# Second group norm of a triangle-update kernel: sums by block inside the mix, factors in three pieces, SyncE issues the stores of x1, two p2 units turned inside the mix

### What is the reference?

```python
def _gn(v, G=32, eps=1e-05):           # mean and variance of each group over image rows and channels
    B_, H_, W_, C_ = v.shape
    g = v.reshape(B_, H_, W_, G, C_ // G)
    m = jnp.mean(g, axis=(1, 2, 4), keepdims=True)
    s = jnp.var(g, axis=(1, 2, 4), keepdims=True)
    return ((g - m) / jnp.sqrt(s + eps)).reshape(v.shape)

# layer 0: 4x4 windows of shifted pixels, a 16x16 product with fc_w, + fc_b, put back
x = x + _L0_conv_ref(_gn(x), fc_w, fc_b)

# layer 1: z1 = _gn(x), z2 and z3 are inputs (1, 64, 256, 256)
a, b_, c = _ln(z1.T), _ln(z2.T), _ln(z3.T)              # layer norms over 64 channels
z12 = _lin(a, l1) * sigmoid(_lin(a, g1));  z13 = _lin(a, l2) * sigmoid(_lin(a, g2))
p2  = _lin(b_, l3) * sigmoid(_lin(b_, g3)); p3 = _lin(c, l4) * sigmoid(_lin(c, g4))
t1 = jnp.einsum('bikc,bkjc->bijc', p2, z12)
t2 = jnp.einsum('bikc,bjkc->bjic', p3, z13)
z = sigmoid(_lin(a, g5)) * _lin(_ln(t1 + t2), l5)
x = x + elu(z).T
```

### What does the change do?

- The sums of the second norm are taken by pairs of window blocks inside the mix, after slots 21 (four of the eight blocks), 28 (two) and 31 (two). Deviations are taken from each block's own mean; the difference of the block means from the group mean is added in three small operations of 8 columns after the first small product. The two small products now write to bank 4.
- The factors are made in three pieces, for block 0, blocks 1 to 3, and blocks 4 to 7, the last after the gate of unit 23; GpSimd waits for as many pieces as its unit needs.
- SyncE, not ScalarE, issues the 32 stores of x1, in one program with the loads of z2.
- Units 16 and 17 of p2 are turned in slots 28 and 29 (before in 30 and 31), and the first of the remaining p2 products takes banks 6 and 7, so that it waits for slot 29 and no longer for slot 30.
- Four quarters of the statistics of chunk 4 of z2 stood between the steps of the first norm; they stand now ahead of slots 0, 1 and 2 of the mix. Three matmuls of the seven that keep the clock before the mix are gone.

```diff
@@ -281,6 +281,9 @@
         MIX_STATS = {GN_STATS + 1: 13, GN_STATS + 2: 20, GN_STATS + 3: MIXSLOTS - 5}
+
+        SUMS_AT = {21: (2, 2), MIXSLOTS - 4: (0, 1), MIXSLOTS - 1: (1, 1)}
+        NORM_PIECES = ((0, 1), (1, WB // 2), (WB // 2, WB))
         BY_DVE = [UNITS_SET + e for e in (6, 7)]
@@ -320,6 +323,12 @@
             return len([u for u in range(unit + 1) if by_pool(u) == by_pool(unit)])
+        def norms_of(unit):
+
+            if set_of(unit) == Z13:
+                return len(NORM_PIECES)
+            return 1 if chunk_of(unit) % CHUNKS_SET < CHUNKS_SET // (WB // 2) else 2
+
         def scaled(eng, unit):
@@ -331,7 +340,7 @@
             if g < SLOT0[Z12]:
-                return (2 + 2 * (g % 2)) * BANK, g - 1
+                return ((2, 4) if g < UNITS_SET // 2 else (6, 2))[g % 2] * BANK, g - 1
             first = max(s for s in SLOT0.values() if s <= g)
@@ -443,8 +452,20 @@
                     load(("x", k))
-                for n in range(4, CHUNKS_SET):
-                    load(n)
+                load(GN_STATS)
+                for n, k in enumerate(MIX_ORDER):
+                    if n == 3:
+                        load(GN_STATS + 1)
+                        load(GN_STATS + 2)
+                    if n == 9:
+                        load(GN_STATS + 3)
+                    wb, h0 = k // PER_WB, k % PER_WB * MIX_H
+                    to_cols, to_rows = xr[k][:, 0:CHUNK // 2], xr[k][:, CHUNK // 2:CHUNK]
+                    stored = st_S if k in X_S else st_A if k in X_A else st_Z if k in X_Z else st_B
+                    sp.wait_ge(x1_r, 2 * n + 2)
+                    sp.dma_start(x1_cols[:, (wb * ROWWIN + h0) * C:(wb * ROWWIN + h0 + MIX_H) * C], to_cols).then_inc(stored, 16)
+                    sp.dma_start(view(x1_rows, (h0 // 2 * WB // 2 + wb) * TILE, [[WB // 2 * TILE, MIX_H // 2], [1, TILE]]),
+                                 view(to_rows, 0, [[TILE, MIX_H // 2], [1, TILE]])).then_inc(stored, 16)
                 sp.wait_ge(st_A, 32 * len(X_A))
@@ -489,7 +510,7 @@
                         else:
-                            pool.wait_ge(norm_3 if s == P3 else norm_r, 1)
+                            pool.wait_ge(*((norm_3, 1) if s == P3 else (norm_r, norms_of(unit))))
                         loaded(pool, n)
@@ -676,7 +697,7 @@
                 group_mean(gq[:, 0:WB], WB, 2)
-                keep_clock(7, 7)
+                keep_clock(4, 7)
                 pe.wait_ge(gn_in, 3)
@@ -695,10 +716,10 @@
                     ins.then_inc(mixed, 1)
-                    if MIXSLOTS - 10 <= m < MIXSLOTS - 2:
+                    if MIXSLOTS - 10 <= m < MIXSLOTS - 4:
                         keep_clock(2, 0)
-                    if m >= MIXSLOTS - 2:
-                        turn(half + m - MIXSLOTS + 2)
+                    if MIXSLOTS - 4 <= m < MIXSLOTS - 2:
+                        turn(half + m - MIXSLOTS + 4)
                 pe.wait_ge(x1_r, MIXSLOTS - 2)
@@ -706,12 +727,13 @@
                     if u < half + 2:
-                        pe.wait_ge(x1_r, MIXSLOTS - 1 + u - half)
+                        pe.wait_ge(x1_r, MIXSLOTS - 2 + u - half)
                     project(u)
                     if u == half:
-                        group_mean(gq[:, 0:WB], 3 * WB, 4)
-                    if u == half + 2:
-                        group_mean(gq[:, 0:WB], 4 * WB, 5)
+                        pe.wait_ge(x1_r, MIXSLOTS)
+                        group_mean(gq[:, 0:WB], 3 * WB, 4, small_bank_2)
+                    if u == half + 1:
+                        group_mean(gq[:, 7 * WB:8 * WB], 4 * WB, 5, small_bank_2)
                 for e in range(2, 8):
@@ -848,12 +870,11 @@
                 act.activation(gq[:, 2 * WB:3 * WB], gq[:, 2 * WB:3 * WB], ACT.Sqrt).then_inc(gn_root, 1)
-                root(GN_STATS)
                 act.wait_ge(bias_r, 1)
                 for m in range(MIXSLOTS):
                     k, part = MIX_ORDER[m // 2], m % 2
-                    wb, h0 = k // PER_WB, k % PER_WB * MIX_H
+                    wb = k // PER_WB
                     to_cols, to_rows = xr[k][:, 0:CHUNK // 2], xr[k][:, CHUNK // 2:CHUNK]
@@ -864,13 +885,8 @@
                     ins.then_inc(x1_r, 1)
-                    if part == 1:
-                        stored = st_S if k in X_S else st_A if k in X_A else st_Z if k in X_Z else st_B
-                        act.wait_ge(x1_r, m + 1)
-                        act.dma_start(x1_cols[:, (wb * ROWWIN + h0) * C:(wb * ROWWIN + h0 + MIX_H) * C], to_cols
-                                      ).then_inc(stored, 16)
-                        act.dma_start(view(x1_rows, (h0 // 2 * WB // 2 + wb) * TILE, [[WB // 2 * TILE, MIX_H // 2], [1, TILE]]),
-                                      view(to_rows, 0, [[TILE, MIX_H // 2], [1, TILE]])).then_inc(stored, 16)
+                    if m == 3:
+                        root(GN_STATS)
                     for n in MIX_STATS:
@@ -878,8 +894,8 @@
                                 act.activation(spare[:, 0:1], eps, ACT.Sigmoid)
-                    if m >= MIXSLOTS - 2:
-                        copy_turned(half + m - MIXSLOTS + 2)
+                    if MIXSLOTS - 4 <= m < MIXSLOTS - 2:
+                        copy_turned(half + m - MIXSLOTS + 4)
                 for u in range(half, UNITS_SET):
@@ -1083,17 +1099,14 @@
                 dve.wait_ge(gn_in, 1)
-                p_stats(GN_STATS, [0, 1])
                 dve.wait_ge(gn_mm, 1)
                 link(dve.tensor_copy(gm, bank[small_bank][:, 0:WB]))
                 link(dve.tensor_tensor(q, view(x_mv, 0, [[2, WB]]), gm, ALU.subtract))
                 link(dve.tensor_tensor(q, q, q, ALU.mult))
                 dve.tensor_tensor(q, q, view(x_mv, 1, [[2, WB]]), ALU.add).then_inc(gn_in, 1)
                 rs, sm = gq[:, 2 * WB:3 * WB], gq[:, WB:2 * WB]
-                p_stats(GN_STATS, [2])
                 dve.wait_ge(gn_mm, 2)
                 dve.tensor_scalar(rs, bank[small_bank][:, WB:2 * WB], EPS, None, ALU.add).then_inc(gn_var, 1)
-                p_stats(GN_STATS, [3])
                 dve.wait_ge(gn_root, 1)
@@ -1109,8 +1122,40 @@
                 dve.memset(view(others, 2, others.ap[1:]), 0.0)
+                m_mean, m_var = gq[:, 0:WB], gq[:, 6 * WB:7 * WB]
+
+                def window_sums(wb, n):
+
+                    def both(x, at, step, dims):
+                        return view(x, at + wb * step, [[WB // 2 * step, 2], [step, n], *dims])
+
+                    mean_w, sum_w, var_w = (both(x, 0, 1, []) for x in (m_mean, s1, m_var))
+                    mean_h = both(m_mean, 0, 1, [[0, ROWWIN]])
+                    mu_w, t_w = (both(x, 0, ROWWIN, [[1, ROWWIN]]) for x in (mu, t_a))
+                    fill = [[3 * SLOT_H, n * ROWWIN // SLOT_H], [3, 2]]
+                    filled = 3 * ((WB // 2 + wb) * ROWWIN + SLOT_H - 2) + 1
+                    link(dve.tensor_copy(view(m_tuples, filled, fill), view(m_tuples, filled - 3 * 2, fill)))
+                    link(dve.tensor_tensor(mu_w, both(m_tuples, 1, 3 * ROWWIN, [[3, ROWWIN]]),
+                                           both(bias_x, 0, 1, [[0, ROWWIN]]), ALU.add))
+                    link(dve.tensor_reduce(sum_w, mu_w, AXIS.X, ALU.add))
+                    ins = dve.tensor_scalar(mean_w, sum_w, 1.0 / ROWWIN, None, ALU.mult)
+                    if wb == MIX_ORDER[-1] // PER_WB:
+                        ins.then_inc(gn_in, 1)
+                        dve.wait_ge(gn_in, 4)
+                    else:
+                        link(ins)
+                    link(dve.tensor_tensor(t_w, mu_w, mean_h, ALU.subtract))
+                    link(dve.tensor_tensor(t_w, t_w, t_w, ALU.mult))
+                    link(dve.scalar_tensor_tensor(t_w, both(m_tuples, 2, 3 * ROWWIN, [[3, ROWWIN]]), 1.0 / C, t_w,
+                                                  ALU.mult, ALU.add))
+                    link(dve.tensor_reduce(sum_w, t_w, AXIS.X, ALU.add))
+                    link(dve.tensor_scalar(var_w, sum_w, 1.0 / ROWWIN, None, ALU.mult))
+
+                s1 = gq[:, 5 * WB:6 * WB]
                 for m in range(MIXSLOTS):
                     k, part = MIX_ORDER[m // 2], m % 2
+                    if m < 3:
+                        p_stats(GN_STATS, ([0, 1], [2], [3])[m])
                     dve.wait_ge(mixed, m + 1)
@@ -1119,42 +1164,45 @@
                     ins.then_inc(m_bn, 1)
-                    if m == 1:
+                    if m == 5:
                         p_norm_of(GN_STATS)
                     for n, last in MIX_STATS.items():
                         if last - 4 < m <= last:
                             p_stats(n, [m - last + 3])
                         if m == last + 2:
                             p_norm_of(n)
-                dve.wait_ge(m_bn, MIXSLOTS)
-                dve.wait_ge(st_Z, 32 * len(X_Z))
+                    if m in SUMS_AT:
+                        dve.wait_ge(m_bn, m + 1)
+                        dve.wait_ge(st_Z, 32 * len(X_Z))
```

(48 more changed lines are left out.)

### Where does the old version spend its time?

How to read it: one execution, slowest core, us unless ns; L and a number is a source line. 1 busy time by engine, 2 the same in 40 slices (tenths; PEclk the granted TensorE clock), 3 DMA queues, 4 the chain that set the end, 5 groups by cost and what they waited for, 6 DMA issues and landing times.

```text
span 462.8 us, 10445 instructions; the slowest of 8 cores (452.3 to 462.8 us)
## 1 busy us (share of the span) xinstructions
PE 397.0 (86%) x3860; PEld 318.8 (69%) x3860; DVE 373.4 (81%) x940; ACT 278.1 (60%) x579; POOL 289.9 (63%) x247
## 2 busy tenths in 40 slices
PE   0687669996989697989999899999999998997993
PEld 0265458432345576767878689988888888997892
DVE  2989998876989444567776999279999997699795
ACT  0145754564667565677767635487777776234794
POOL 0699793520643737779980049049999990793596
PEclk9999899997999887999999999999999999999998
DMA  7999993399999545566795761055444522804885
GB/s 224 330 344 343 343 334 99 107 219 345 309 255 303 167 121 174 183 203 230 212 290 145 256 231 76 1 183 185 183 185 183 184 93 61 215 1 140 191 282 207
DMA packets 48745, 94.17 MB, mean 203 GB/s; under 512 B 18740, under 2 KB 35510, under 8 KB 41016
## 3 DMA queue, kind: packets, MB, share of 16 engines
q1 hardware_dynamic: 27448, 72.54, 49.3%
q10 hardware_dynamic: 21248, 20.97, 14.5%
HBM read 68.34 MB, written 25.17 MB: 202 GB/s over the span
## 4 chain that ended last, share of the span: by engine, by line
PE 55%; DVE 10%; ACT 8%; POOL 6%; issue 4%; ACTq 3%; DMA 2%; POOLq 0%; DVEq 0%
PE ps L619 17%; PE ps L644 12%; PE ps L634 7%; PE ps L603 6%; DVE arena L959 5%; PE ps L593 5%; PE ps L696 5%; ACTq L872 2%; DMA sg_d<-arena 2%; ACT arena L864 2%; POOL arena L566 2%; ACT arena L861 2%; POOL arena L504 1%; PE ps L762 1%; ACT arena L792 1%
## 5 line engine op out<-in xcount | busy, mean ns | idle before, releaser
L495 POOL TENSOR_TENSOR arena<-arena 128x512 f32<-128x512 f32 x126 | 158.0, 1274 | 126.9 <-DVE arena L977 67.9
L619 PE MATMUL ps<-arena 64*128 64x128 f32 x1536 | 115.2, 290 | 1.7 <-ACT arena L792 0.8
L619 PEld LDWEIGHTS ps<-arena 64*128 64x128 f32 x1536 | 99.2, 194 | 8.4 <-issue 5.9
L800 ACT ACTIVATE arena<-ps 128x512 f32<-128x512 f32 x96 | 57.4, 598 | 49.8 <-PE ps L619 23.9
L792 ACT ACTIVATE arena<-ps 128x512 f32<-128x512 f32 x128 | 76.0, 597 | 4.1 <-PE ps L593 2.3
L1010 DVE TENSOR_TENSOR arena<-arena 128x512 f32<-128x512 f32 x73 | 72.3, 1001 | 0.1
L1025 DVE TENSOR_TENSOR arena<-ps,arena 128x512 f32<-128x512 f32 x76 | 51.6, 682 | 25.1 <-ACT arena L800 25.1
L696 PE MATMUL ps<-arena 128*128 128x512 f32 x128 | 61.5, 622 | 7.5 <-ACT arena L864 7.2
L959 DVE BATCH_NORM_STATS2 arena<-arena 128x6 f32<-128x128 f32 x256 | 53.6, 280 | 11.9 <-DMA arena<-z 11.8
L593 PE MATMUL ps<-arena 128*128 128x128 f32 x256 | 44.6, 303 | 21.0 <-ACT arena L792 19.3
L498 POOL TENSOR_TENSOR arena<-arena 128x512 f32<-128x512 f32 x55 | 59.8, 1087 | 4.3
(11 more groups left out here) (126 smaller groups left out, 478.1 us busy)
## 6 DMA issues: line engine op xcount, KB each, us to landing
arena<-z SPq DMA_DIRECT2D x24, 1024.0 KB, 7.3
arena<-x SPq DMA_DIRECT2D x16, 1024.0 KB, 20.8
x_cols<-arena ACTq DMA_DIRECT2D x16, 512.0 KB, 5.0
x_rows<-arena ACTq DMA_DIRECT2D x16, 512.0 KB, 6.4
arena<-x_cols SPq DMA_DIRECT2D x8, 1024.0 KB, 6.8
arena<-x_rows SPq DMA_DIRECT2D x8, 1024.0 KB, 5.4
sg_d<-arena ACTq DMA_DIRECT2D x16, 256.0 KB, 6.3
arena<-x_cols SPq DMA_DIRECT2D x16, 256.0 KB, 7.0
```

The source lines that it names most:

```text
L495: pool.tensor_tensor(x, x, factor_ap(unit, shift_p, shift_3, shift_x), ALU.add).then_inc(shifted, 1)
L619: ins = pe.matmul(o, x, w, start=True, stop=True)
L800: act.activation(dst, src, ACT.Sigmoid).then_inc(sig, 1)
```

### What were the times without the change?

| what | us |
|---|---|
| median of 3 runs | 464.13 |
| the profiled execution | 464.58 |
| its span on the slowest core (core 4; the 8 cores: 452.3 to 462.8) | 462.8 |
| TensorE matmul busy | 397.0 (86%) |
| VectorE busy | 373.4 (81%) |
| ScalarE busy | 278.1 (60%) |
| GpSimd busy | 289.9 (63%) |

### What did the forecast say?

The prediction took VectorE to set the mix's pace. The mix would end 1 to 2 us later, but the first gate 6 to 7 us earlier: 464.1 - 6 = 458.2 us, range 452 to 464.

### What happened to the run time?

New time over old: 1.0091, so slower.

The changed kernel takes 468.0 us (median; 467.28 to 470.21) against 464.19 us of the kernel before (460.93 to 467.64), 12 runs each: a ratio of 1.0091, 95% interval 1.0067 to 1.0116. It is slower by 0.9%. The profiled execution took 470.21 us; its slowest core is core 1, with a span of 468.4 us.

The account below looks back on a forecast made before the run.

Parts of the forecast that it names:

- VectorE paces the mix: In the mix: between 80 and 155 us VectorE waits 5.5 us for TensorE, 4.3 us for z2, and works the rest.
- VectorE's waits take in most of the added work: In the mix: waits of 9.8 us absorb most of about 3.5 us statistics and 6 us sums; end 1 to 2 us later.
- The second sums are over before the first product's answer comes: Behind the mix: remaining first sums take about 1 us, and second sums finish before the small product's answer.
- The first gate comes 6 to 7 us sooner: In p2 behind the mix: VectorE's first gate runs at about 169 to 170 us instead of 176.28.
- Of the slow clock part stays: In p2 behind the mix: part of TensorE's slow clock (0.57 for 8 us) stays, since TensorE still waits for sums.
- ScalarE's issuing of the stores is mostly hidden: In the mix: removing ScalarE's store issue is mostly hidden, as the long middle issue coincides with VectorE's remaining z2 wait.
- The danger named for the other side: In the mix: stores and z2 loads in one SyncE program delay chunks; 8 us later, about 466 us; slower over 1%: 0.07.
- The units of p2 behind the gate move along, and later loads of x1 cost nothing: After the gate: 11 p2 units move along; x1 loads start about when they did, costing nothing; z12 read 15 us later.

### Why was the prediction wrong?

The measured outcome is a slowdown of 0.9%; a gain of 1.3%, to 458.2 us, was forecast (464.1 less 6 is 458.1). **The main cause: the change puts the second small product of the second norm one p2 unit earlier in TensorE's program, ahead of the data it needs, and TensorE stands in front of it for 3.8 us and then runs part of p2 at the lower clock.** With the product alone put back behind unit 18, all else as changed, the kernel goes from 1.0091 of the time before to 0.9935. These two ratios were taken on different chips; in the profiles the stretch from the first norm to z12 falls from 124.4 to 118.4 us, which bears them out. What made the data late is GpSimd: it normalizes p2's last units during the sums. With that work moved away, and the product left where the change puts it, the ratio is 1.001. The mix, 3.7 us longer, is the second part.

- *VectorE paces the mix: right.* The change adds about 9.7 us of work to it (6.2 of sums, 3.5 of statistics); with the 6.2 us of sums moved behind the mix, it fell by 5.8 us, from 78.1 to 72.3.
- *VectorE's waits take in most of the added work, so the mix ends 1 to 2 us later: wrong in size.* It ends 3.7 us longer after the first norm (78.1 against 74.4, medians of the cores). VectorE's waits on the slowest core went from 9.8 to 5.4 us, so they took in 4.4 us; the one for the chunk of z2 was still 3.5 us (4.3 before). In this kernel the sums are dearer inside the mix than behind it: with all of them behind, the ratio is 1.0031 and not 1.0091.
- *The second sums are over before the first product's answer comes: wrong.* The answer came 2.9 us behind the mix and the sums ended at 5.8 us. The first sums that are left were put at about 1 us and took 1.5. In the second sums, the subtraction, the square and the fused addition over 128 columns took 1.09, 1.09 and 1.02 us, as GpSimd was at work on SBUF; the same three take 0.29, 0.29 and 0.32 us inside the mix, where it was idle. Two correcting operations of 8 columns took 0.99 and 1.19 us. The input of the second product was ready 8.3 us behind the mix; with GpSimd out of the way, 4.1 us, and then the second sums were indeed over 0.1 us before the answer. The kernel before shows the same stretching (its first addition over 512 columns took 1.66 us beside GpSimd, a later one 0.69 us without), but there it could hardly be seen: TensorE had two units to do between the products, and waited 0 to 1.5 us.
- *The first gate comes 6 to 7 us sooner: wrong, and this step turned the sign.* It comes 21.2 us behind the mix, as against 20.3. The forecast followed VectorE's chain and did not reckon with the product's new place in TensorE's program. ScalarE takes the square root behind unit 19's copies, so the gate hangs on when TensorE reaches unit 19, and that hangs on how long it stands at the small product. With the product one unit later the stretch is 17.2 us and the next one, to z12, 22.6: 3.1 and 2.4 us less than in the kernel before, 5.5 us in all. That is the gain the forecast had in mind, and the longer mix (78.5 against 74.4) takes most of it.
- *Of the slow clock part stays: it grew.* Between 150 and 205 us the time at the lower level went from 9.9 to 13.2 us. With the product one unit later it is 3.3 us, with GpSimd out of the sums 4.9 us. What the clock costs apart from the wait was not separated: with all sums behind the mix it was low for about 17 us, and that kernel was still faster than the changed one.
- *ScalarE's issuing of the stores is mostly hidden, so its removal brings little: not settled.* With the stores given back to ScalarE, the ratio rose from 1.0091 to 1.0194, on another chip, which speaks for a gain of up to 1% from SyncE's issuing; the stretches from the first norm to z12 were 124.2 and 124.4 us and show none of it.
- *The danger named for the other side, that z2 loads held behind stores in one SyncE program end the mix 8 us later, for about 466 us: it did not come.* VectorE's wait for z2 was 3.5 us, 4.3 us before. That the measured 468.0 us lies near that figure is chance; the mix grew by VectorE's own work, and less than half as much.
- *The units of p2 behind the gate move along, and later loads of x1 cost nothing: right within 0.5 us.* From the gate to z12 it is 25.5 us, 25.0 before; z12 to the triangle takes 65.9 and 66.0 us, the rest 194.2 and 194.6.

The Trainium skill bears on one of these steps. The Trainium skill, "SBUF — State Buffer", section "Who interferes with whom", states that a VectorE instruction with two SBUF inputs contends with a GpSimd instruction that reads SBUF, that the order of issue decides who blocks, and that tensor_reduce never contends on this chip. The trace agrees: the tensor_tensor operations took 1.09 us beside GpSimd's and 0.29 us without, the tensor_reduce 0.29 us in both, and the subtraction with one input in PSUM 0.16 us while GpSimd multiplied; where VectorE's addition began 0.01 us first, it took 0.33 us and GpSimd's operation 1.21 us instead of 1.05.

Open: the product one unit later, GpSimd's order and the sums behind the mix were each run alone; what two or all of them bring together was not run. The changed kernel was not timed on the same chip as these runs. What the stores by SyncE are worth is not settled either.

### What carries over to other kernels?

A small product that closes a chain on another engine belongs in TensorE's program where its data are ready, with independent work ahead of it: one unit too early cost 1.3% here by the profiles and 1.6% by the ratios, twice the 0.65% that the change brings without that fault. Before a chain of small VectorE operations is priced by its columns, look at what GpSimd does in the same microseconds; here each operation with two inputs in SBUF took as long as GpSimd's, and a chain of small ones paid that at each step. Work moved into gaps costs nothing only if there are gaps: add up the waits of the engine that paces the stage, and count on less than all of them.

### What did the runs show of the hardware that was not expected?

- VectorE and GpSimd in step: while GpSimd ran additions and multiplications of 128x512 in SBUF (1.04 to 1.09 us each), VectorE's operations with two inputs in SBUF took 1.02 to 1.09 us for 128 columns and 0.99 to 1.19 us for 8 columns (the latter beside multiplications of 1.24 us each); alone they took 0.29 to 0.33 and 0.17 us. The times agree to 0.01 us on all eight cores.
- A tensor_scalar on 2 columns, with one input in SBUF, took 0.55 and 0.64 us beside GpSimd and 0.17 us without.
- From 160 to 190 us the mean granted clock was 0.77, 0.84 and 0.70 in three windows of 10 us in the changed kernel, whose TensorE waited 3.8 us until 166.69; in the kernel with the later product, whose TensorE waited 2.1 us until 169.76, it was 1.00, 0.66 and 1.00.
